# Perceiver layer on eight cores: filler matmuls left out, weight scales taken another way, and the quantisation of the weights ordered anew

## The chip, the cores and the metric

The kernel runs on the 8 cores of one Trainium2 chip. Each core has five engines that run side by side and meet at semaphores: TensorE (PE, matrix products and its weight loads, PEld), VectorE (DVE), ScalarE (ACT), GpSimd (POOL) and SyncE (SP), which issues every DMA here. The time of a run is that of the slowest core, in microseconds (us). The batch of 64 is split, 8 sequences for each core; every core loads all weights, and the cores exchange nothing.

## What is computed

One perceiver layer in float32 on `x` [64, 32, 256] with a context `ctx` [64, 257, 256]:

```
x = x + xattn(layernorm(x), ctx)      # 16 heads of 64, causal: additive mask -10000
x = x + attn(layernorm(x))            # 16 heads of 16, causal
x = x + ffn(layernorm(x))             # gate and up 256 -> 704, down 704 -> 256

def fp4_quant_dequant(x):             # blocks of 16 along the last dimension
    scale = max(max(abs(block)) / 6.0, 1e-12)
    xn = block / scale
    return nearest of (0, .5, 1, 1.5, 2, 3, 4, 6) to |xn|, * sign(xn) * scale
def fp4_linear(x, w): return fp4_quant_dequant(x) @ fp4_quant_dequant(w).T
ffn(x) = fp4_linear(silu(fp4_linear(x, w_gate)) * fp4_linear(x, w_up), w_down)
```

The cross attention is causal, so 32 queries see 32 of the 257 context rows (with an additive mask, not an absolute one). The kernel computes only these, and proves at run time from bounds on the scores that the others have no weight; for inputs where the proof fails there is a second path, which does not run here.

## The kernel before, in words

**Tiling.** A core holds 8 sequences of 32 rows, 256 rows of `x`, as two tiles `t` of 128 partitions. Each stage is done for tile 0 and tile 1. A float32 matmul shows as two records in the trace, so "x32" for TensorE is 16 matmuls.

**Order.** The order of every engine is written out by hand at the end of its block, as a list of calls. Engines are strict queues: a call that waits holds all calls behind it. Three lists matter here, with the PE list that they feed.

**Loads.** SP issues keys, `xw_k` in four parts, `x`, half of the gate and up weights, `xw_q`, `xw_v`, the other half, the down weights; the rest later.

**Start.** PE first runs `keep_warm(q_bank(1, 1), 6)`, six products of the identity whose result nobody reads (line 765), then `project_k_as_loaded` (line 561), which takes the parts of `xw_k` as they land, transposes, `project_k(1)`, and `project_q(0)` (line 549), which waits for `xw_q`.

**Quantising the weights.** The three weight matrices lie in six pieces of 128 x 704, numbered 0 to 5. For each piece DVE finds the largest magnitude of each block (`top_w`, line 1186), the scale (`scale_w`, 1191), its inverse (`invert_w`, 1195) and the scaled weights (`units_w`, 1201). ACT squares them (`square_w`, 959). Rounding to the grid is two subtractions with the square as a base: on DVE as `lean_w` and `round_w` (both line 1206), or on POOL (lines 422 and 424) for the pieces in `POOL_PIECES`; for those ACT must also add a base first (`raise_to_base`, 954). POOL multiplies the rounded weights by their scale (`quantise`, 435). Pieces share two buffers: `units_w(i)` waits until piece i-2 is quantised. PE then transposes the pieces (`turn_weights`, 639) and ACT copies them out (`copy_weights`, 973).

**Second attention.** `norm_cross(t)` on DVE adds the residual (1258) and takes mean and variance, POOL's `root(1, t, t)` (394) gives one over the root, `normalise_a(t)` (274) applies it, PE transposes (`turn_axn`, 537), ACT copies (`copy_axn`, 987), and PE projects (`project_aqk`, 656). `spread_ak` (1002) and `copy_aq` (992) on ACT put keys and queries where `scores_a` (671, 677) reads them; DVE's `top_a` (1272) and `shift_a` (1277) and ACT's `exp_a` (1016) follow. POOL's `residual(t)` (455) adds the bias row for later.

**Feed-forward.** DVE normalises and quantises `x` (`centre_x` to `rescale_x`, with `sixth_x` at 1324), PE makes gate and up (716), ACT the silu, DVE and POOL quantise the hidden rows, PE transposes them (`turn_fh`, 734) and makes the down product (744). Before the down product of each tile stands `warm_down(t, 2)`, two more products of the identity (765). `bound_heads` (754, 755) and `bound_tops` (759, 760) belong to the proof.

## Time and profile before

| | |
|---|---|
| median of 3 runs | 100.69 us (100.13 to 101.5) |
| time of the profiled execution | 100.82 us |
| its span on the slowest core (core 3) | 99.1 us |
| spans of the eight cores | 94.0 to 99.1 us |
| busy, core 3: PE / PEld / DVE / ACT / POOL | 88.5 / 67.7 / 70.0 / 43.6 / 39.2 us |
| chain that ended last, core 3 | PE 70%, DMA 11%, DVE 7%, SPq 6%, ACT 2%, issue 2% |

How to read it. The span runs from the first to the last instruction of a core, and the time of the execution has 1.7 us more around it. "The granted clock" is the share of TensorE's full clock that the chip granted. The chain that ended last is followed back from the last instruction: at each step to what released it, or to the instruction before it on its own engine. In the timeline a row has the start and the duration in us, the engine, line and operation, what it writes and reads, the shape, a count, and in brackets the idle time before it with what ended it. Rows of a count above 1 are several instructions merged, and their duration is that of all. The profile took the slowest core, core 3, and every row is of it unless its group says otherwise.

### The profile page before, as it was taken

Reading aid. Unit: us, or ns where it says so; the run is one execution under the profiler, and the core shown is the slowest. Engines: PE = TensorE matmul, PEld = TensorE weight load, DVE = VectorE, ACT = ScalarE, POOL = GpSimd, SP = SyncE. Lnnn points to the kernel's source line nnn. Section 1 sums busy time; section 2 is a strip of 40 time slices with the busy share of each in tenths; the row PEclk is TensorE's granted clock in tenths of the full one; section 3 lists DMA queues with packets and bytes.
Section 4 is the critical chain, followed back from the end, with each engine's and each line's share of the span. In section 5 each row is a group of like instructions: output and inputs, shape, how many; then the busy total and the mean of one; then the engine's idle time right before and its main releaser. Section 6 shows DMA issues by size and latency. Waiting matters only on the chain.

```text
span 99.1 us, 2830 instructions; the slowest of 8 cores (94.0 to 99.1 us)
## 1 busy us (share of the span) xinstructions
PE 88.5 (89%) x1210; PEld 67.7 (68%) x1210; DVE 70.0 (71%) x142; ACT 43.6 (44%) x84; POOL 39.2 (40%) x59
## 2 busy tenths in 40 slices
PE   0199699999999999999989999989979999979990
PEld 0199599998956454698869797767636656756850
DVE  0007109968999989999878499869999776767213
ACT  0000099387040299835018789496521454330300
POOL 3003868999992006873216014502020069530000
PEclk9999999888888888888888888888888888888886
DMA  2979999992282764996500000000000000000101
GB/s 39 214 196 163 306 325 383 313 336 111 39 310 93 192 228 85 316 222 108 187 0 0 7 0 0 7 0 7 3 7 0 0 0 0 0 0 0 53 0 53
DMA packets 3025, 10.66 MB, mean 108 GB/s; under 512 B 320, under 2 KB 960, under 8 KB 2496
## 3 DMA queue, kind: packets, MB, share of 16 engines
q1 hardware_dynamic: 3008, 10.43, 36.1%
q8 instruction: 11, 0.18, 0.7%
q14 instruction: 6, 0.05, 0.3%
HBM read 10.17 MB, written 0.26 MB: 105 GB/s over the span
## 4 chain that ended last, share of the span: by engine, by line
PE 70%; DMA 11%; DVE 7%; SPq 6%; ACT 2%; issue 2%
PE bank L716 12%; DMA xwq<-xw_q 11%; PE bank L549 9%; PE bank L626 9%; PE bank L582 9%; PE bank L744 8%; PE bank L656 5%; PE bank L614 3%; SPq L328 3%; PE bank L600 3%; PE bank L663 2%; PE bank L639 2%; PE bank L537 2%; PE bank L734 2%; SPq L354 2%
## 5 line engine op out<-in xcount | busy, mean ns | idle before, releaser
L716 PE MATMUL bank<-guT,f_xqT 128*128 128x384 f32 (+1 forms) x32 | 12.0, 539 | 0.7 <-ACT f_xqT L1024 0.7
L1206 DVE SCALAR_TENSOR_TENSOR f_h<-f_hg,f_h 128x704 f32<-128x704 f32 x8 | 11.5, 1443 | 1.2 <-ACT f_hg L959 1.1
L394 POOL TENSOR_TENSOR ln_rstd<-ln_ve,neg_half 128x1 f32<-128x1 f32 x6 | 3.4, 564 | 21.5 <-DVE ln_ve L270 21.3
L422 POOL TENSOR_TENSOR f_h<-f_hg,f_h 128x704 f32<-128x704 f32 (+2 forms) x4 | 5.2, 1303 | 14.4 <-ACT f_hg L954 14.4
L716 PEld LDWEIGHTS bank<-guT,f_xqT 128*128 128x128 f32 x32 | 6.9, 222 | 5.0 <-issue 2.7
L582 PE MATMUL bank<-xwv,keysT 128*128 128x512 f32 x16 | 9.2, 713 | 0.0
L549 PE MATMUL bank<-xnT,xwq 128*128 128x128 f32 x64 | 9.0, 310 | 0.1
L626 PE MATMUL bank<-xwo,oT 128*128 128x256 f32 x32 | 8.9, 443 | 0.0
L549 PEld LDWEIGHTS bank<-xnT,xwq 128*128 128x128 f32 x64 | 8.6, 221 | 0.4 <-DMA xwq<-xw_q 0.3
L765 PE MATMUL bank<-ident 128*128 128x128 f32 x20 | 4.3, 384 | 4.6 <-issue 4.6
L626 PEld LDWEIGHTS bank<-xwo,oT 128*128 128x128 f32 x32 | 6.9, 222 | 2.1 <-issue 1.0
L266 DVE BATCH_NORM_STATS2 ln_stats<-x 128x6 f32<-128x256 f32 x6 | 2.6, 425 | 8.1 <-DMA x<-x 8.0
L744 PE MATMUL bank<-dnT,kT 128*128 128x256 f32 (+1 forms) x24 | 7.6, 460 | 0.7 <-ACT kT L1053 0.6
L765 PEld LDWEIGHTS bank<-ident 128*128 128x128 f32 x20 | 3.9, 287 | 4.6 <-issue 4.6
L978 ACT ACT_TABLE_LOAD x1 | 1.3, 1283 | 12.3 <-DMA xwk<-xw_k 12.3
L744 PEld LDWEIGHTS bank<-dnT,kT 128*128 128x128 f32 (+1 forms) x24 | 4.8, 219 | 2.6 <-ACT kT L1053 0.9
L424 POOL TENSOR_TENSOR f_h<-f_hg,f_h 128x704 f32<-128x704 f32 (+2 forms) x4 | 6.3, 1568 | 0.3
L1186 DVE TENSOR_REDUCE w_amax<-gu_raw 128x44 f32<-128x704 f32 x4 | 3.4, 866 | 4.0 <-DMA gu_raw<-w_gu 4.0
L561 PE MATMUL bank<-keysT,xwk 128*128 128x128 f32 x32 | 5.3, 326 | 0.8 <-DMA xwk<-xw_k 0.8
L435 POOL TENSOR_TENSOR gu_raw<-f_h,w_scale 128x704 f32<-128x704 f32 x4 | 5.5, 1385 | 0.9 <-DVE f_h L1206 0.8
L561 PEld LDWEIGHTS bank<-keysT,xwk 128*128 128x128 f32 x32 | 4.9, 239 | 1.2 <-DMA xwk<-xw_k 1.2
L435 POOL TENSOR_TENSOR dn_raw<-f_h,w_scale 128x704 f32<-128x704 f32 x2 | 2.8, 1387 | 7.1 <-DVE f_h L1206 7.1
(144 smaller groups left out, 190.0 us busy)
## 6 DMA issues: line engine op xcount, KB each, us to landing
slab<-ctx_rows SPq DMA_DIRECT2D x4, 514.0 KB, 5.3
gu_raw<-w_gu SPq DMA_DIRECT2D x2, 704.0 KB, 11.5
xwk<-xw_k SPq DMA_DIRECT2D x4, 256.0 KB, 6.0
xwq<-xw_q SPq DMA_DIRECT2D x1, 1024.0 KB, 10.6
xwv<-xw_v SPq DMA_DIRECT2D x1, 1024.0 KB, 13.1
xwo<-xw_o SPq DMA_DIRECT2D x1, 1024.0 KB, 6.3
sw<-sw_all SPq DMA_DIRECT2D x1, 1024.0 KB, 8.0
dn_raw<-w_dn SPq DMA_DIRECT2D x1, 704.0 KB, 15.9
```

The lines of the kernel that those rows point to most:

```text
L422: step(g.tensor_tensor(a, base, a, ALU.subtract))
L424: step(g.tensor_tensor(a, base, a, ALU.subtract))
L435: g.tensor_tensor(blocks(piece[i]), blocks(w_xn[:, i % 2, :]), spread(w_scale[:, i, :], FB), ALU.mult).then_inc(s_wq, 1)
L549: last = mm(to(t, half)[:, i * P:(i + 1) * P], w[:, k, j * P:(j + 1) * P], src[:, k, :], start=(k == 0), stop=(k == KD - 1))
L561: last = mm(kv_bank(0, half)[:, i * P:(i + 1) * P], wk[:, k, j * P:(j + 1) * P], keysT[:, k, 0:P], start=(k == 0 and i == 0), stop=(k == K ...
L582: last = mm(kv_bank(t, half), keysT[:, k, t * P:(t + 1) * P], wv[:, k, half * 512:(half + 1) * 512], start=(k == 0), stop=(k == KD - 1))
L626: last = mm(y_of(t), oT[:, t, j, :], wo[:, j, :], start=(j == 0), stop=(j == XP - 1))
L656: last = mm(to[:, j * P:(j + 1) * P], sw[:, w, k, j * P:(j + 1) * P], a_xnT[:, t, k, :], start=(k == 0), stop=(k == KD - 1))
L716: last = mm(to, f_xqT[:, n % T, k, :], guT[:, k, cols], start=(k == 0), stop=(k == KD - 1))
L744: last = mm(own(t, 0)[:, 0:D], f_hqT[0:m, t, c, :], dnT[0:m, c, :], start=(c == 0), stop=(c == FC - 1))
L765: mm(to[:, 0:P], ident[:], ident[:], start=True, stop=True)
L1206: return ve.scalar_tensor_tensor(out=a, in0=square, scalar=GRID_BASE, in1=a, op0=ALU.add, op1=ALU.subtract)
```

## The change

- **PE:** `keep_warm` and `warm_down` are gone: the six products at the start, the two before each down product. `down(1, 0)` now stands ahead of `bound_heads`.
- **Scales of weights:** `w_amax` has two entries for each block, filled once with 6e-12; `top_w` writes the first, and the scale is the maximum of the two. The division by six is gone from the scales and stands as a constant in the later factors (`UNITS`, the scale of the silu, `TOP ** -3`, `TOP ** -4`). `sixth_x` is gone.
- **Shares of rounding:** `POOL_PIECES` is (2, 4) and was (0, 3). DVE rounds 0, 1, 3 and 5. POOL's two steps have separate calls, `lean_w` and `round_w`, and other work may stand between them.
- **Order:** DVE prepares piece 4 before `watch_q` and rounds piece 5 before `top_a(0)`; ACT squares pieces 4 and 5 before `copy_axn(0)`, and `load_square` brings in a function table at the start; in the last stage two ACT copies and DVE's `lean_h(1, 0)`, `round_h(1, 0)` change places.

```diff
-    POOL_PIECES = (0, 3)
+    POOL_PIECES = (2, 4)
...
+                def lean_w(i):
+                    pool.wait_ge(s_wg, i + 1)
+                    step(g.tensor_tensor(w_xn[:, i % 2, :], w_xg[:, i % 2, :], w_xn[:, i % 2, :], ALU.subtract))
+
                 def round_w(i):
-                    pool.wait_ge(s_wg, i + 1)
-                    to_grid(w_xg[:, i % 2, :], w_xn[:, i % 2, :])
+                    step.sync()
+                    step(g.tensor_tensor(w_xn[:, i % 2, :], w_xg[:, i % 2, :], w_xn[:, i % 2, :], ALU.subtract))
...
-                round_w(0)
                 quantise(0)
                 quantise(1)
-                round_w(3)
+                lean_w(2)
+                round_w(2)
                 quantise(2)
                 quantise(3)
                 root(1, 0, 0)
+                lean_w(4)
+                root(1, 1, 1)
+                round_w(4)
+                quantise(4)
                 square_top_q()
-                root(1, 1, 1)
                 residual(0)
                 residual(1)
-                quantise(4)
                 quantise(5)
...
                 pe.wait_ge(s_ident, 1)
-                keep_warm(q_bank(1, 1), 6)
...
                 turn_fh(0, 0)
-                warm_down(0, 2)
                 down(0, 0)
...
                 turn_fh(1, 0)
-                warm_down(1, 2)
                 turn_fh(1, 1)
+                down(1, 0)
                 bound_heads()
-                down(1, 0)
                 down(1, 1)
...
+                load_square()
                 square_wk()
...
                 exp(0)
+                square_w(2)
                 copy_v(0)
-                square_w(2)
                 exp(1)
+                square_ctx(0)
                 square_w(3)
-                square_ctx(0)
                 copy_o(0)
+                copy_v(1)
                 square_ctx(1)
-                copy_v(1)
+                square_w(4, False)
                 copy_o(1)
+                raise_w(4)
                 square_ctx(2)
+                square_w(5)
                 copy_axn(0)
                 spread_ak(0)
                 copy_aq(0)
                 copy_axn(1)
                 copy_av(0)
-                square_w(4)
-                square_w(5)
                 exp_a(0, 0)
...
-                    link(("w", i), ve.tensor_reduce(w_amax[:, i, :], blocks(piece[i]), AX_X, ALU.max,
+                    link(("w", i), ve.tensor_reduce(w_amax[:, i, :, 0:1], blocks(piece[i]), AX_X, ALU.max,
                                                     apply_absolute_value=True))
...
-                    link(("w", i), ve.tensor_scalar(w_scale[:, i, :], w_amax[:, i, :], 1.0 / 6.0, 1e-12, ALU.mult, ALU.max))
+                    link(("w", i), ve.tensor_reduce(w_scale[:, i, :], w_amax[:, i], AX_X, ALU.max))
...
-                def sixth_x(n):
-                    t = n % T
-                    after(("x", n))
-                    link(("x", n), ve.tensor_scalar(fx_amax[:, t, :], fx_amax[:, t, :], 1.0 / 6.0, None, ALU.mult))
...
+                step(ve.memset(w_amax[:], TOP * LEAST))
...
-                lean_w(2)
-                round_w(2)
+                lean_w(3)
+                round_w(3)
+                top_w(4)
+                scale_w(4)
+                invert_w(4)
+                units_w(4)
                 watch_q()
-                top_w(4)
                 top_w(5)
-                scale_w(4)
                 norm_cross(0)
-                invert_w(4)
+                scale_w(5)
+                invert_w(5)
                 normalise_a(0)
-                units_w(4)
+                units_w(5)
                 norm_cross(1)
-                scale_w(5)
                 normalise_a(1)
-                invert_w(5)
-                units_w(5)
+                lean_w(5)
+                round_w(5)
                 top_a(0)
                 shift_a(0)
-                lean_w(4)
-                round_w(4)
                 turn_a(0, 0)
                 turn_a(0, 1)
-                lean_w(5)
-                round_w(5)
```

**Where instructions come to stand.** POOL, from the last two products with a scale before the second attention (line 435, in the changed kernel 443) on. Line 394 (398) is the root, 475 (483) is `square_top_q`, 455 (463) is `residual`, 432 and 436 are the new `lean_w` and `round_w`. Before:

```order
L435 TENSOR_TENSOR gu_raw<-f_h,w_scale 128x704 x2
L394 TENSOR_TENSOR ln_rstd<-ln_ve,neg_half 128x1
L475 TENSOR_TENSOR b_q<-b_q 128x8
L394 TENSOR_TENSOR ln_rstd<-ln_ve,neg_half 128x1
L455 TENSOR_TENSOR a_res<-x,bo_rows 128x256 x2
L435 TENSOR_TENSOR dn_raw<-f_h,w_scale 128x704 x2
```

Now:

```order
L443 TENSOR_TENSOR gu_raw<-f_h,w_scale 128x704 x2
L398 TENSOR_TENSOR ln_rstd<-ln_ve,neg_half 128x1
L432 TENSOR_TENSOR f_h<-f_hg,f_h 128x704
L398 TENSOR_TENSOR ln_rstd<-ln_ve,neg_half 128x1
L436 TENSOR_TENSOR f_h<-f_hg,f_h 128x704
L443 TENSOR_TENSOR dn_raw<-f_h,w_scale 128x704
L483 TENSOR_TENSOR b_q<-b_q 128x8
L463 TENSOR_TENSOR a_res<-x,bo_rows 128x256 x2
L443 TENSOR_TENSOR dn_raw<-f_h,w_scale 128x704
```

A subtraction over 704 columns now stands directly behind each of the two roots.

ACT, from `copy_o(1)` (949, in the changed kernel 948) to `exp_a(0, ...)` (1016, 1018). Line 983 (985) is `square_ctx(2)`, 987 (989) is `copy_axn`, 1002 (1004) is `spread_ak(0)`, 992 (994) `copy_aq(0)`, 959 (957) is `square_w`, 953 is `raise_w(4)`. Before:

```order
L949 COPY oT<-bank 128x4x8x32
L983 ACTIVATE slab,b_ctx<-slab 128x1028
L987 COPY xnT<-bank 128x256
L1002 ACTIVATE oT<-bank,head_rows 128x8x32 x4
L992 ACTIVATE a_qT<-bank 128x256
L987 COPY xnT<-bank 128x256
L1011 COPY a_v<-bank 128x16x16
L959 ACTIVATE f_hg<-f_h 128x704 x2
L1016 ACTIVATE probs<-probs 128x256 x2
```

Now:

```order
L948 COPY oT<-bank 128x4x8x32
L953 ACTIVATE f_hg<-f_hg,grid_base 128x704
L985 ACTIVATE slab,b_ctx<-slab 128x1028
L957 ACTIVATE f_hg<-f_h 128x704
L989 COPY xnT<-bank 128x256
L1004 ACTIVATE oT<-bank,head_rows 128x8x32 x4
L994 ACTIVATE a_qT<-bank 128x256
L989 COPY xnT<-bank 128x256
L1013 COPY a_v<-bank 128x16x16
L1018 ACTIVATE probs<-probs 128x256 x2
```

The square of piece 5 now stands ahead of `copy_axn(0)`.

DVE, from `units_w` of piece 4 or 5 through the second normalisation to `top_a(0)` and `shift_a(0)`. Before:

```order
L1191 TENSOR_SCALAR w_scale<-w_amax 128x44
L274 TENSOR_SCALAR xn<-x,ln_mv,ln_rstd 128x256
L1195 RECIPROCAL w_inv<-w_scale 128x44
L1201 SCALAR_TENSOR_TENSOR f_h<-dn_raw,w_inv 128x704
L1272 TENSOR_REDUCE a_max<-bank 128x16
L1277 TENSOR_TENSOR probs<-bank,a_max 128x512
L1206 SCALAR_TENSOR_TENSOR f_h<-f_hg,f_h 128x704 x2
```

Now:

```order
L1209 SCALAR_TENSOR_TENSOR f_h<-dn_raw,w_inv 128x704
L1266 TENSOR_TENSOR x<-bank,x 128x256
L270 BN_STATS ln_stats<-x 128x6
L272 BN_AGGR ln_mv<-ln_stats 128x2
L274 TENSOR_SCALAR ln_ve<-ln_mv 128x1
L278 TENSOR_SCALAR xn<-x,ln_mv,ln_rstd 128x256
L1214 SCALAR_TENSOR_TENSOR f_h<-f_hg,f_h 128x704 x2
L1280 TENSOR_REDUCE a_max<-bank 128x16
L1285 TENSOR_TENSOR probs<-bank,a_max 128x512
```

The two roundings (line 1206, now 1214) of piece 5 come ahead of `top_a(0)`, and `units_w(5)` (now 1209) ahead of `norm_cross(1)` (now 1266).

## Rows read from the trace of the kernel before

**Rows 1.** Span and mean granted TensorE clock of each core.

```profile
core 0: 96.0 us, clock 0.945
...
core 3: 99.1 us, clock 0.844
...
core 5: 94.0 us, clock 1.000
```

**Rows 2.** The chain that ended last, core 3: start, duration, what.

```profile
6.94 10.59 DMA xwq<-xw_q
...
43.81 6.52 PE bank L626 x24
...
51.06 2.42 PE bank L656 x16
...
60.21 0.26 PE bank L671 x2
...
91.59 0.54 PE bank L765 x4
```

**Rows 3.** Timeline of PE at the start, core 3.

```profile
4.62 2.93 PE L765 MATMUL bank<-ident 128*128 128x128 f32 x12 [4.62 <-issue]
7.34 2.97 PE L561 MATMUL bank<-keysT,xwk 128*128 128x128 f32 x16
...
13.51 3.74 PE L549 MATMUL bank<-keysT,xwk 128*128 128x128 f32 x32
```

**Rows 4.** The same timeline, core 0.

```profile
15.72 3.76 PE L549 MATMUL bank<-keysT,xwk 128*128 128x128 f32 x32
```

**Rows 5.** Groups by line: count, busy us, mean ns, idle before.

```profile
L1206 DVE SCALAR_TENSOR_TENSOR f_h<-f_hg,f_h 128x704 f32<-128x704 f32 x8 | 11.5, 1443 | 1.2 <-ACT f_hg L959 1.1
...
L1191 DVE TENSOR_SCALAR w_scale<-w_amax 128x44 f32<-128x44 f32 x6 | 4.3, 713 | 0.0
```

**Rows 6.** Timeline of DVE.

```profile
33.25 0.18 DVE L1191 TENSOR_SCALAR w_scale<-w_amax 128x44 f32<-128x44 f32 x1
...
38.66 3.99 DVE L1206 SCALAR_TENSOR_TENSOR f_h<-f_hg,f_h 128x704 f32<-128x704 f32 x2
...
47.09 0.41 DVE L1258 TENSOR_TENSOR x<-bank,x 128x256 f32<-128x256 f32 x1
...
49.04 0.41 DVE L274 TENSOR_SCALAR xn<-x,ln_mv,ln_rstd 128x256 f32<-128x256 f32 x1 [0.34 <-POOL ln_rstd L394]
49.36 0.89 DVE L1201 SCALAR_TENSOR_TENSOR f_h<-dn_raw,w_inv 128x704 f32<-128x704 f32 x1
...
52.33 0.81 DVE L274 TENSOR_SCALAR xn<-x,ln_mv,ln_rstd 128x256 f32<-128x256 f32 x1 [0.57 <-POOL ln_rstd L394]
...
57.19 1.81 DVE L1206 SCALAR_TENSOR_TENSOR f_h<-f_hg,f_h 128x704 f32<-128x704 f32 x2
...
67.93 0.18 DVE L1324 TENSOR_SCALAR fx_amax<-fx_amax 128x16 f32<-128x16 f32 x1
```

**Rows 7.** Timeline of POOL.

```profile
27.57 2.73 POOL L435 TENSOR_TENSOR gu_raw<-f_h,w_scale 128x704 f32<-128x704 f32 x2
37.93 1.68 POOL L422 TENSOR_TENSOR f_h<-f_hg,f_h 128x704 f32<-128x704 f32 x1 [7.63 <-ACT f_hg L954]
...
51.74 0.55 POOL L394 TENSOR_TENSOR ln_rstd<-ln_ve,neg_half 128x1 f32<-128x1 f32 x1 [2.57 <-DVE ln_ve L270]
52.26 1.46 POOL L455 TENSOR_TENSOR a_res<-x,bo_rows 128x256 f32<-128x256 f32 x2
```

**Rows 8.** Timeline of ACT.

```profile
50.63 0.37 ACT L987 COPY xnT<-bank 128x256 f32<-128x256 f32 x1 [4.72 <-PE bank L537]
...
55.10 1.47 ACT L959 ACTIVATE f_hg<-f_h 128x704 f32<-128x704 f32 x2
57.30 0.72 ACT L1016 ACTIVATE probs<-probs 128x256 f32<-128x256 f32 x2 [0.73 <-DVE probs L1277]
57.93 1.55 ACT L1002 ACTIVATE oT<-bank,head_rows 128x256 f32<-128x256 f32 x4
```

69 lines of the change are left out of this document (36 added, 33 removed).

## The prediction, made before the changed kernel ran

> **What bounds the kernel now.** I read the spans of the cores first. The slowest core has a mean granted clock of 0.844 and a span of 99.1 us, core 5 at 1.000 has 94.0 [rows 1]: the time is that of a core with slow TensorE, so the sums are made on core 3. Its chain of waits comes next. It waits for `xw_q` until 17.53 [rows 2]; from there to the transposes of the second attention it is TensorE almost without a gap, and TensorE again at the end. So on this core work of DVE, ACT and POOL has slack as long as it comes before TensorE asks for it. `project_out`, 24 records from 43.81 to 50.33 [rows 2], marks two such moments: its first third, tile 0, is done at 46.0, the rest, tile 1, at 50.33. Then the timelines of DVE, POOL and ACT between 46 and 61, where TensorE asks them most often.
>
> Two things show in the timelines. **DVE and POOL hold each other up.** `normalise_a(0)` took 0.41 with POOL idle, `normalise_a(1)` took 0.81 while POOL did `residual(0)`, and ended 0.13 after it [rows 6, 7]. Two roundings of 704 columns took 1.81 with POOL idle and 3.99 beside POOL's subtractions [rows 6, 7]. And POOL goes from one instruction to the next at once: `residual(0)` starts at 52.26 as the root ends, ahead of the normalisation at 52.33 that waited for the same root. The Trainium skill (SBUF — State Buffer, "SBUF: two separate sides") says that the two engines share a port pair under an exclusive lock: a DVE instruction that uses both ports or has two SBUF inputs, and a GpSimd one, wait for each other's whole instruction. By that rule the trace agrees: 0.81 against 0.41.
>
> **The change, part by part.** The profiled execution took 100.82, 0.13 above the median of 100.69.
>
> *Start.* The six products ran from 4.62, 12 records in 2.93, 0.244 each; `project_k(1)` took 3.74 for 32, 0.117 each [rows 3]. That ratio is that of TensorE's two levels, 1.2 and 2.4 GHz. The 16 records from 7.34 took 2.97, so some 9 were slow (9 x 0.244 + 7 x 0.117 = 3.0) and the clock rose near 9.4, 4.8 after the first product. Without them the first product is at about 7.3. If the rise comes as much later, at 12.1, 20 slow records are through by then and 12 fast ones end near 13.6, 0.3 later than before. `project_k(1)` then ends at 17.55 instead of 17.25 [rows 3], and its two transposes (0.2) reach past the 17.53 at which `xw_q` lands. I take **+0.3**. Bounds: 0 (the clock rises early, the parts of `xw_k` and `xw_q` hide it) and +2.2: on core 0 `project_k(1)` ended at 15.72 + 3.76 = 19.48 [rows 4], with the transposes 2.2 after 17.53. `load_square` moves a table load off ACT's first square; ACT then waits for TensorE instead, 0.
>
> *DVE up to `norm_cross(0)`.* Before, this started at 47.09 [rows 6], 1.1 after its input. New in front of it: one more pair of roundings (1.8) and inverse and units of piece 4 (0.4 + 0.9), 3.1. Gone: the scale took 0.713 on average, 0.18 in the row with POOL idle [rows 5, 6], 4.3 - 6 x 0.18 = 3.2 in all; a reduction over 88 elements reads one tensor and is not held, I take 0.18. Gone too are the holds of the 704-wide roundings, 11.5 - 8 x 0.9 = 4.3 [rows 5], of which 0.7 lie later, so 3.6, and 1.1 of waiting for ACT [rows 5]. New holds: with POOL's sums of `bound_weights` between them, units and roundings of pieces 0 and 1 alternate with POOL; I walked through them one by one and get 3.0, and 0.4 for `units_w(2)` and a softmax division. 47.09 + 3.1 - 3.2 - 3.6 - 1.1 + 3.4 = 45.7, just ahead of 46.0. So DVE waits for TensorE, and `norm_cross(0)` starts at 46.05. Worth nothing by itself; the cover is 0.3.
>
> *The second normalisation.* From the start of `norm_cross(0)` to the end of its root are 1.92, as before: 47.97. POOL's next is `lean_w(4)`, 1.68 wide as in [rows 7], and its input is ready (`raise_w(4)` is over near 46). It holds `normalise_a(0)` until 49.65, end 49.75; TensorE needs it at 50.33. Then `units_w(5)`, 0.85, to 50.55. ACT's queue now has `square_w(5)`, which waits for it, ahead of `copy_axn(0)`: 0.7 to 51.25, and the copy starts there, not at 50.63 [rows 8]: **0.6 late**, and `project_aqk(0)` runs 51.7 to 54.1, not 51.06 to 53.48 [rows 2]. `norm_cross(1)` starts behind `units_w(5)`, its root ends at 52.4, POOL's `round_w(4)` follows at once for 1.68, and `normalise_a(1)` ends at 54.2: transposes at 54.25 instead of 53.48, **0.8 late**. POOL goes on with `quantise(4)`, 1.4 (half of [rows 7]'s 2.73), to 55.6. Behind it DVE's `lean_w(5)` to 56.35 and, after `square_top_q`, `round_w(5)` to 57.35, both now ahead of `top_a(0)`, whose scores are there at 56.5 (54.25, and 2.25 for transposes, `project_av` and `scores_a` as before). Two softmax steps later, 1.35, `exp_a(0)` starts at 58.7 instead of 57.30, `spread_ak(1)` at 59.4 instead of 57.93 [rows 8], and `scores_a(1)` waits for it and `copy_aq(1)` until 61.3 instead of 60.21 [rows 2]. I take **+1.1**, which contains the 0.6 and 0.8. The two squares of 1.47 that ACT loses before `exp_a(0)` [rows 8] lay in its idle time, and pieces 4 and 5 are quantised earlier than TensorE asks. Bounds: 0 (nothing is held, below) and +3.
>
> *`sixth_x`.* 0.18 [rows 6] and a handover in the chain from the second attention to the gate product, **-0.2**; of tile 1 it is hidden behind gate and up.
>
> *Last stage.* The four records before `down(0, 0)` fill the time of ACT's copy: 0. Those before `down(1, 0)` are on the chain with 0.54 [rows 2], of which some 0.15 come back as a wait for the copy: **-0.4**. The roundings of tile 1 end later but well before 91, where TensorE asks for them: 0.
>
> Sum: +0.3 + 1.1 - 0.2 - 0.4 = +0.8, a profiled execution of 101.6 and, from the median, **101.5 us**.
>
> **Rivals.**
>
> *DVE comes late to `norm_cross(0)` (slower).* The cover is 0.3 us and rests on how DVE and POOL alternate in the first 12 us of weight work. Four roundings held like the pair in [rows 6], 1.1 each, are 4.4 where I have 1.6 in my 3.0: 2.8 more, 2.5 past the cover. Past 46.0 every microsecond goes through `normalise_a(0)`, `units_w(5)`, `square_w(5)` to `copy_axn(0)` undiminished. At half of it to all of it, 1.1 to 2.5, 1.8 in the middle: 100.7 + 0.8 + 1.8 = 103.3. For it: the chain is long and strict. Against it: POOL's sums get shorter with each halving.
>
> *The start stays slow.* If all cores of the slow kind start as core 0 did [rows 4], 2.2 replaces 0.3: 103.4. The skill has a rule that speaks against this change (TensorE: Matmul & The Clock Gate, "The HAM clock gate"): the low clock is the default, and activity releases it. The trace agrees with 0.244 against 0.117 a record. Against it: the slow products now run without a gap over the landings of `xw_k`, and core 0 spent its 2.2 with a span of only 96.0 [rows 1].
>
> *Nothing is held where it matters.* If DVE's normalisations get in ahead of POOL's wide subtractions and `square_w(5)` does not delay the copy, the middle costs 0, and -0.3 is left: 100.4. Against it: POOL's start at 52.26 ahead of DVE's 52.33 [rows 6, 7].
>
> *The clock rises (faster).* Less work for TensorE early on may leave the slow cores at 1.00 as core 5: 94.0 + 1.7 + 0.8 = 96.5. The same page of the skill says that a limiter takes a die to 13/16 once three cores run dense matmuls, by current. Against it: the products removed are about a twentieth of the 88.5 us of TensorE, and multiply an identity; the dense work that follows is the same.
>
> **How the numbers follow.** A measurement of this kernel tells about 2% from no change: 98.7 and 102.7. Chances: my forecast 0.47, DVE late 0.19, slow start 0.07, nothing held 0.19, the clock 0.08. The time is that of the likeliest, 101.5. The range reaches to "nothing held", less the 0.3 of the start and some scatter, and to both slower rivals: 99.7 to 103.4. Faster by over 2% is the clock alone, 0.08; slower by over 2% are the two slower rivals but for their low ends, and the upper end of the forecast, 0.26; within 2% the rest, 0.66.
>
> **What would show it.** Right: on a core near clock 0.84, `normalise_a(0)` and `normalise_a(1)` (now line 278) last over 1 us each beside POOL's lines 432 and 436; `copy_axn(0)` starts after `square_w(5)`; the six scale rows are 0.2 each; the scores of tile 1 start about 1 us later counted from the end of `project_out`; records of `project_k_as_loaded` are slow to 12 us. Wrong: `normalise_a` of 0.4, a DVE that reaches `norm_cross(0)` more than 0.5 after its input, `project_q` starting after 19 us, or no core with a clock below 0.9.

## The result: slower by 1.8%, and the profile after

The changed kernel took 102.45 us (median of 4 runs, 101.92 to 102.93), the kernel before beside it 100.81 (4 runs, 100.13 to 101.5). The ratio is 1.018, with an interval of 1.009 to 1.028: the changed kernel is slower, and whether by more than 2% stays open. Ratios compare executions in the faster of two states, medians and mean spans take in all of them, and the profiled execution of either kernel counts as the slower state. The time lies 0.95 above the forecast of 101.5 and inside its range. The profiled execution took 102.38, with a span of 100.6 on its slowest core.

The spans come first here too (core, span, mean granted TensorE clock of the changed kernel):

```profile
core 0: 98.5 us, clock 1.000
core 1: 100.6 us, clock 0.949
core 2: 99.2 us, clock 0.940
core 3: 99.8 us, clock 0.945
core 4: 98.1 us, clock 0.981
core 5: 97.4 us, clock 0.982
core 6: 98.0 us, clock 0.995
core 7: 93.9 us, clock 0.982
```

Before, the slowest core had clock 0.844 and core 5, at 1.000, was 5 us ahead of it [rows 1]. Now no core is below 0.940, and core 0, at 1.000, still needs 98.5. So what grew is the path that every core has in common. The change did not lift the clock, however: of 55 other executions of the kernel before, only four had a core below 0.9, and of five of the changed one none. The core at 0.844 belonged to the execution that was profiled, and not to the kernel. The page of the slowest core, core 1, shows where the time went (TensorE's busy tenths and granted clock in 40 slices of 2.5 us):

```profile
PE   0009899999694499999944999988895999977990
PEclk9999999999999669999997559999999999999999
```

TensorE has two holes, slices 13 and 14 (30 to 35 us) and 21 and 22 (50 to 55 us), and with each the granted clock falls (slices 14 and 15, 22 to 24). The second one is what the prediction called the second normalisation. TensorE there, core 1 (start, duration, what, count, idle time before with its releaser):

```profile
45.85 5.60 PE L636 MATMUL bank<-xwo,oT 128*128 128x256 f32 x24
52.88 0.44 PE L547 MATMUL bank<-ident,xn 128*128 128x128 f32 x2 [1.43 <-DVE xn L278]
54.76 3.78 PE L666 MATMUL bank<-xnT,sw 128*128 128x128 f32 x16 [1.44 <-ACT xnT L989]
```

`project_out` ends at 51.45; TensorE waits 1.43 for the normalised tile, transposes it, waits 1.44 for ACT's copy of it, and then runs `project_aqk(0)` in 3.78. The same stretch of a core of the kernel before that had the full clock there, core 4:

```profile
44.38 5.45 PE L626 MATMUL bank<-xwo,oT 128*128 128x256 f32 x24
50.63 0.44 PE L537 MATMUL bank<-ident,xn 128*128 128x128 f32 x2 [0.80 <-DVE xn L274]
51.53 2.05 PE L656 MATMUL bank<-xnT,sw 128*128 128x128 f32 x16 [0.46 <-ACT xnT L987]
```

From the end of `project_out` to `project_aqk(0)` that is 1.70 there and 3.31 now, 1.61 more: 0.63 in the first wait and 0.98 in the second. Both causes stand in the timelines of the changed kernel. DVE, core 1:

```profile
49.12 0.41 DVE L1266 TENSOR_TENSOR x<-bank,x 128x256 f32<-128x256 f32 x1
...
51.08 1.75 DVE L278 TENSOR_SCALAR xn<-x,ln_mv,ln_rstd 128x256 f32<-128x256 f32 x1
52.74 0.88 DVE L1209 SCALAR_TENSOR_TENSOR f_h<-dn_raw,w_inv 128x704 f32<-128x704 f32 x1
...
55.49 1.75 DVE L278 TENSOR_SCALAR xn<-x,ln_mv,ln_rstd 128x256 f32<-128x256 f32 x1 [0.67 <-POOL ln_rstd L398]
```

POOL, core 1:

```profile
50.48 0.56 POOL L398 TENSOR_TENSOR ln_rstd<-ln_ve,neg_half 128x1 f32<-128x1 f32 x1 [5.53 <-DVE ln_ve L274]
51.00 1.67 POOL L432 TENSOR_TENSOR f_h<-f_hg,f_h 128x704 f32<-128x704 f32 x1
...
55.42 1.67 POOL L436 TENSOR_TENSOR f_h<-f_hg,f_h 128x704 f32<-128x704 f32 x1
```

ACT, core 1:

```profile
45.98 0.79 ACT L957 ACTIVATE f_hg<-f_h 128x704 f32<-128x704 f32 x1 [1.10 <-DVE f_h L1209]
46.68 0.99 ACT L948 COPY oT<-bank 128x1024 f32<-128x1024 f32 x1
...
53.65 0.79 ACT L957 ACTIVATE f_hg<-f_h 128x704 f32<-128x704 f32 x1 [4.16 <-DVE f_h L1209]
54.35 0.35 ACT L989 COPY xnT<-bank 128x256 f32<-128x256 f32 x1
```

`normalise_a(0)` takes 1.75 for the work of 0.41 [rows 6]: POOL's `lean_w(4)` starts at 51.00, 0.08 ahead of it, and the normalisation ends 0.16 behind it. Then `units_w(5)` runs until 53.62, ACT's `square_w(5)` begins at 53.65, and `copy_axn(0)`, whose transposes were done at 53.32, gets its turn at 54.35.

Where did the rest go? The timelines of TensorE were cut at five landmarks, and each stage averaged over the eight cores of one profiled execution (us; "standing" is idle time that the rows put down to "issue", inside the second column):

| kernel | start of `project_q` | to end of `project_out` | of it standing | to `project_aqk(0)` | to `project_aqk(1)` | to `down(0, 0)` | to `bound_tops` |
|---|---|---|---|---|---|---|---|
| before | 18.5 | 30.4 | 0.25 | 1.46 | 4.63 | 28.7 | 9.7 |
| after | 19.4 | 30.6 | 1.5 | 3.20 | 5.30 | 28.1 | 9.3 |
| cores with full clock in that stage, before | | | | 1.70 | 4.63 | 27.98 | 8.96 |
| the same, after | | | | 3.31 (core 5: 2.52) | 4.59 | 28.10 or 27.68 | 8.91 |

The mean of the middle stages grew by 1.7 and 0.7, the first by 0.9. The last two columns fell, but only because more cores of the profiled execution of before had the low clock there; at full clock they changed by +0.12 and -0.05. The 28.10 is that of cores 0, 5 and 6, whose clock stayed up in `project_aqk(0)`. Cores 1, 4 and 7, whose clock fell there, take 27.68 and so have 0.42 of their loss back.

### The profile page after: what moved, and what is told of

Read it like the earlier page. It is cut to its first block, busy times and chain, and to the rows that moved or that the text cites. A ratio compares the mean times of both kernels' runs of the same rounds, so it can differ in the third digit from the quotient of the medians.

```text
span 100.6 us, 2790 instructions; the slowest of 8 cores (93.9 to 100.6 us)
## 1 busy us (share of the span) xinstructions
PE 80.1 (80%) x1190; PEld 61.0 (61%) x1190; DVE 68.1 (68%) x141; ACT 44.2 (44%) x85; POOL 40.6 (40%) x59
## 4 chain that ended last, share of the span: by engine, by line
PE 48%; DVE 22%; issue 9%; DMA 8%; ACT 7%; SPq 3%; POOL 1%; DVEq 0%
PE bank L559 11%; DMA xwk<-xw_k 8%; PE bank L726 8%; PE bank L754 7%; PE bank L592 5%; PE bank L666 4%; PE bank L610 3%; PE bank L571 3%; DVE b_q L1259 2%; PE bank L547 2%; DVE f_h L1209 2%; PE bank L673 2%; DVE f_h L1214 2%; DVE w_amax L1194 2%; ACT oT L1004 1%
## 5 line engine op out<-in xcount | busy, mean ns | idle before, releaser
L571 PE MATMUL bank<-keysT,xwk 128*128 128x128 f32 x32 | 6.8, 390 | 7.8 <-DMA xwk<-xw_k 7.8
L726 PE MATMUL bank<-guT,f_xqT 128*128 128x384 f32 (+1 forms) x32 | 9.9, 463 | 0.7 <-ACT f_xqT L1026 0.7
L1214 DVE SCALAR_TENSOR_TENSOR f_h<-f_hg,f_h 128x704 f32<-128x704 f32 x8 | 8.8, 1116 | 0.1
L957 ACT ACTIVATE f_hg<-f_h 128x704 f32<-128x704 f32 x6 | 4.7, 790 | 5.8 <-DVE f_h L1209 5.8
L666 PE MATMUL bank<-xnT,sw 128*128 128x128 f32 x32 | 5.8, 356 | 1.4 <-ACT xnT L989 1.4
L666 PEld LDWEIGHTS bank<-xnT,sw 128*128 128x128 f32 x32 | 5.3, 261 | 1.9 <-ACT xnT L989 1.7
L610 PE MATMUL bank<-kT,qT 64*32 64x32 f32 x256 | 3.1, 206 | 3.5 <-issue 3.5
L454 POOL TENSOR_TENSOR guT<-guT 128x512 f32<-128x512 f32 (+4 forms) x5 | 5.7, 1134 | 0.4
L980 ACT ACTIVATE guT<-xwk 128x2048 f32<-128x2048 f32 x1 | 1.9, 1912 | 8.5 <-DMA xwk<-xw_k 8.5
L278 DVE TENSOR_SCALAR xn<-x,ln_mv,ln_rstd 128x256 f32<-128x256 f32 x4 | 4.7, 1169 | 1.0 <-POOL ln_rstd L398 0.9
```

The source lines that it names most:

```text
L454: step(g.tensor_tensor(heads[:, :, 0:w], heads[:, :, 0:w], heads[:, :, w:2 * w], ALU.add))
L571: last = mm(kv_bank(0, half)[:, i * P:(i + 1) * P], wk[:, k, j * P:(j + 1) * P], keysT[:, k, 0:P], start=(k == 0 and i == 0), stop=(k == K ...
L610: last = mm(q_bank(t, half)[q, j * SQ:(j + 1) * SQ], qT[rows, t, j, q], kT[rows, t, j, q], start=False, stop=(j == XP - 1), tile_position= ...
L666: last = mm(to[:, j * P:(j + 1) * P], sw[:, w, k, j * P:(j + 1) * P], a_xnT[:, t, k, :], start=(k == 0), stop=(k == KD - 1))
L726: last = mm(to, f_xqT[:, n % T, k, :], guT[:, k, cols], start=(k == 0), stop=(k == KD - 1))
L1214: return ve.scalar_tensor_tensor(out=a, in0=square, scalar=GRID_BASE, in1=a, op0=ALU.add, op1=ALU.subtract)
```

## The experiments

One time of this kernel is the slowest of eight cores, and it scatters by 2%. Beside it I give the mean span of the eight cores, averaged over all runs of a kernel, with its standard error; it separates about 0.5 us. The kernel before has 95.6 ± 0.13 (44 runs) with a median time of 100.7, the changed one 98.14 ± 0.17 (5 runs), 102.5. Difference: +2.6 in the mean. Runs were taken in batches, and the kernel before, run in three of them, had means of 95.46, 95.74 and 95.14: a difference between kernels of different batches can be off by as much. Leaving out the executions with a core below clock 0.9 lowers the mean of the kernel before by 0.1, that of `start_warm` by 0.1 and those of `mid_slab`, `ctx_late` and `slab_late` by 0.3 to 0.4, and no other. The name of each run stands with its measurement.

**All of the middle in the order of before.** Four moves in the changed kernel, one each for POOL and DVE and two for ACT:

```diff
 POOL
                 root(1, 0, 0)
-                lean_w(4)
+                square_top_q()
                 root(1, 1, 1)
+                residual(0)
+                residual(1)
+                lean_w(4)
                 round_w(4)
                 quantise(4)
-                square_top_q()
-                residual(0)
-                residual(1)
                 quantise(5)
 ACT
-                square_w(4, False)
                 copy_o(1)
-                raise_w(4)
+                square_w(4)
                 square_ctx(2)
-                square_w(5)
                 copy_axn(0)
 ...
                 copy_av(0)
+                square_w(5)
                 exp_a(0, 0)
 DVE
                 normalise_a(1)
-                lean_w(5)
-                round_w(5)
                 top_a(0)
                 shift_a(0)
                 turn_a(0, 0)
                 turn_a(0, 1)
+                lean_w(5)
+                round_w(5)
```

> The changed kernel with the order around the second normalisation put back: POOL does both roots, square_top_q and both residuals ahead of lean_w(4), round_w(4), quantise(4); ACT squares piece 4 behind copy_o(1) and piece 5 behind copy_av(0); DVE rounds piece 5 behind turn_a(0, 1). Theory M (the middle costs): normalise_a(0) is back at 0.4 us and normalise_a(1) at 0.8, TensorE idles under 0.9 us ahead of the transposes of tile 0 instead of 1.4, project_aqk(0) lasts 2.05 us on every core, and the time falls from 102.4 to 100 or less, since the shorter scales and rounding on DVE stay. Rival S (the start costs, by slow TensorE and late transposes): the time stays at 102 or above, and only the rows of the second attention get shorter.

Measured (`mid_all`): 99.58 (10 runs), ratio 0.995 (0.986 to 1.004), mean span 95.39 ± 0.17. The stage to `project_aqk(0)` is 1.29 on average, the next 4.56, and the 16 records of `project_aqk(0)` take 2.05 on all eight cores. One forecast missed: the wait ahead of the transposes was to be under 0.9, and it is 1.48, 1.20 and 0.92 on cores 1, 4 and 7, where TensorE did not stand still earlier and comes the sooner. So 2.75 of the mean hang on the order in the middle. That is more than the whole difference between the two kernels: the rest of the change is worth something, and other parts of it cost something.

**POOL's move alone.**

> The changed kernel with POOL alone in the order of before around the second normalisation: both roots, square_top_q and both residuals ahead of lean_w(4), round_w(4), quantise(4). ACT keeps square_w(5) ahead of copy_axn(0), DVE keeps the rounding of piece 5 ahead of top_a(0). Theory M splits the middle in two: from the end of project_out to the start of project_aqk(0), 3.31 us in the changed kernel and 1.70 in the one before (cores at full clock), 1.2 to 1.3 fall away with the hold of normalise_a(0), which goes from 1.75 to 0.4; normalise_a(1) goes from 1.75 to 0.8; project_aqk(0) is at 2.05 on most cores. Mean span of the cores 96.2 (changed kernel 98.1, all of the middle put back 95.4). Rival (ACT's square_w(5) sets the copy, and POOL's hold only fills its wait): the stretch stays above 3 and the mean span above 97.5.

Measured (`mid_pool`): 100.74 (10 runs), ratio 1.004 (0.998 to 1.009), mean span 96.10 ± 0.16. POOL's order alone gives 2.0 of the 2.75. The rows of core 0 of this kernel show what it mends and what it leaves:

```profile
43.54 2.00 PE L636 MATMUL bank<-xwo,oT 128*128 128x256 f32 x8
46.66 3.72 PE L636 MATMUL bank<-xwo,oT 128*128 128x256 f32 x16 [1.12 <-ACT oT L948]
50.47 0.44 PE L547 MATMUL bank<-ident,xn 128*128 128x128 f32 x2
52.35 2.05 PE L666 MATMUL bank<-xnT,sw 128*128 128x128 f32 x16 [1.44 <-ACT xnT L989]
```

The wait for the normalisation is gone, and with a single wait of 1.44 left, the clock stays up: 2.05 for the 16 records. The copy behind `square_w(5)` is still late, and so is `copy_o(1)` behind `square_w(4)`, 1.12. Cores that neither stood still nor lost the clock show the steps without the scatter. From the start of `project_q` to that of `project_aqk(0)` such cores take 32.75 in the changed kernel (cores 0, 2 and 6; 31.76 on core 7), 31.4 to 31.5 here, and 30.43 or less with all of the middle put back; before it was 30.4 to 31.6.

**ACT's moves alone.**

```diff
-                square_w(4, False)
                 copy_o(1)
-                raise_w(4)
+                square_w(4)
 ...
-                square_w(5)
                 copy_axn(0)
```

> The changed kernel with ACT alone put back: square of piece 4 behind copy_o(1), square of piece 5 behind copy_av(0). POOL's subtractions stay behind the roots and hold both normalisations at 1.75. Theory M: the stretch from the end of project_out to project_aqk(0) falls from 3.31 to about 1.8 to 2.2 (0.44 of transposes and 0.46 of copy behind a wait of 1.4 less what units_w(5) and the square took, 1.44), the clock stays up for project_aqk(0), and the mean span is 96.5 to 97. Rival (POOL's hold is what costs): the stretch stays near 3 and the mean span above 97.5.

Measured (`mid_act`): 103.46 (4 runs), ratio 1.033 (1.019 to 1.046), mean span 99.81 ± 0.24: 1.7 above the changed kernel, where my theory had it below 97. Number and direction were wrong. Core 0 of it:

```profile
45.75 2.54 PE L636 MATMUL bank<-xwo,oT 128*128 128x256 f32 x11
51.10 0.69 PE L547 MATMUL bank<-ident,xn 128*128 128x128 f32 x2 [2.81 <-DVE xn L278]
52.25 3.79 PE L666 MATMUL bank<-xnT,sw 128*128 128x128 f32 x16 [0.46 <-ACT xnT L989]
...
58.15 0.79 ACT L957 ACTIVATE f_hg<-f_h 128x704 f32<-128x704 f32 x1
...
58.97 1.82 DVE L1213 SCALAR_TENSOR_TENSOR f_h<-f_hg,f_h 128x704 f32<-128x704 f32 x2 [3.50 <-ACT f_hg L957]
60.71 0.68 DVE L1279 TENSOR_REDUCE a_max<-bank 128x16 f32<-128x512 f32 x1
...
62.26 0.63 PE L649 MATMUL bank<-ident,gu_raw 128*128 128x128 f32 x4 [1.62 <-POOL dn_raw L443]
```

The copies are on time now (0.46), TensorE is through `project_out` earlier, and so it waits longer for the same held normalisation, 2.81 in one piece; the clock falls as before. That is the hold of 1.34 on top of the 1.48 of `mid_all`. Even so the two stretches together, from `project_q` to `project_aqk(0)`, take 32.0 on cores 0, 2, 4 and 7, 0.7 less than in the changed kernel. The loss comes behind them. DVE still has `lean_w(5)` ahead of `top_a(0)`; it waits 2.5 to 3.6 on all eight cores for the `square_w(5)` that ACT now does after `copy_av(0)`, and so `top_a(0)` starts at 60.71, 2.0 after its scores were done. POOL's `quantise(5)` comes late by the same wait, and TensorE waits 1.6 to 1.8 for `dn_raw` on all eight cores, a wait that neither kernel had. The stage to `down(0, 0)` takes 29.7 in the mean instead of 28.1, which is nearly the whole loss of 1.7; the stage before it, at the low clock on more of its length, has another 0.7. So ACT's order goes with DVE's: `mid_all` has the same order of ACT, with DVE's rounding out of the way, and no such wait. ACT's and DVE's moves together, with POOL's order as changed, were not run.

**DVE's move alone.**

> The changed kernel with one edit: DVE's lean_w(5) and round_w(5) stand behind the two turn_a of tile 0 and not ahead of top_a(0). Theory (the prediction's third delay is real, 0.3 of its 1.1): the exponentials and scores_a(1) start earlier, the start of project_aqk(0) stays where it is in the changed kernel (3.31 us behind the end of project_out, 2.05 to 3.8 long), and the mean span of the eight cores falls from 98.1 to about 97.6; time 101.5 to 102.3. Rival (the delay is hidden, since TensorE has the second tile's products to do): nothing moves, mean span 98.1, time 102.5. Rival (as with ACT's order alone: DVE's order is only worth something with POOL's): worse than the changed kernel, mean span over 98.5.

Measured (`mid_dve`): 102.57 (4 runs), mean span 97.95 ± 0.33, against 98.14. These runs tell no difference, and neither do they exclude the 0.5 that was forecast. In the rows, the stage from `project_aqk(1)` to `down(0, 0)` is 27.68 on all eight cores of this kernel. In the changed one it is 28.10 on the cores whose clock stayed up, and 27.68 on cores 1, 4 and 7, whose clock had fallen. So the delay is 0.4 on the first kind and hidden on the second.

**Work for TensorE in both waits.** Ten products of the identity ahead of `turn_axn(0)`, and ten ahead of `project_aqk(0)`, in the changed kernel:

```diff
                 project_out(1)
+                keep_warm(own(0, 1), 5)
                 turn_axn(0)
+                keep_warm(own(0, 1), 5)
                 project_aqk(0)
```

> The changed kernel with five products of the identity ahead of turn_axn(0) and five ahead of project_aqk(0), where TensorE idles 1.4 us twice. All waits stay. Theory C (the waits cost twice: once as idle time, and once because TensorE's clock falls to the low level behind them): project_aqk(0), 3.78 us on the slowest core of the changed kernel and 2.05 on core 0, is 2.05 on every core that is not throttled, and the time falls by 1 to 2 us to 100.5 to 101.5. Rival (the clock falls for another reason, or its cost is taken up by later waits for DVE and ACT): the time stays within 0.4 of 102.4.

Measured (`mid_fill`): 102.67 (4 runs), ratio 1.020 (1.011 to 1.028), mean span 97.59 ± 0.06, 0.55 below the changed kernel. The time, forecast at 100.5 to 101.5, missed. Core 0:

```profile
47.61 1.28 PE L776 MATMUL bank<-ident 128*128 128x128 f32 x10
49.20 0.44 PE L547 MATMUL bank<-ident,xn 128*128 128x128 f32 x2 [0.32 <-DVE xn L278]
49.48 1.28 PE L776 MATMUL bank<-ident 128*128 128x128 f32 x10
51.09 2.05 PE L666 MATMUL bank<-xnT,sw 128*128 128x128 f32 x16 [0.33 <-ACT xnT L995]
```

`project_aqk(0)` takes 2.05 on all eight cores, and `project_aqk(1)` follows 4.58 to 4.60 later on all, where the changed kernel has 5.3 to 6.8 on five. So the low clock behind the two waits is a consequence of TensorE being idle in them; it costs a core up to 2.2, and the mean some 0.55 to 0.7. The same waits without the filler brought the clock down on six of eight cores of `start_warm` and seven of `mid_dve` too. In the profiled execution the time did not fall with the mean, since core 5, at 101.9, stood still for 3.98 somewhere else (below); the other seven are at 95.1 to 97.8. For the other three executions, whose slowest cores took 100.5 to 101.3, there is no trace.

**The products at the start, put back into the changed kernel and taken out of the one before.**

```diff
                 pe.wait_ge(s_ident, 1)
+                keep_warm(q_bank(1, 1), 6)
 
                 project_k_as_loaded()
```

> The changed kernel with the six products of the identity at the start put back, nothing else. Theory M: their absence costs 0.3 us, so 102.1, and the cores on which the second attention runs slowly are as many as before. Rival S: the time falls by over 1 us to about 100.9, since project_q starts 1 to 2 us earlier on the slow cores.

> The kernel before without the six products at the start, nothing else. Theory M: 0.3 us more than the kernel before, 101.1. Rival S: 1.5 us more, 102.3. By the bound of the prediction's term it lies between 0 and 2.2 more.

Measured: put back (`start_warm`), 101.07 (10 runs), mean span 97.16 ± 0.16, 0.98 ± 0.23 less than without. That is nearer to Rival S (100.9) than to Theory M (102.1). Taken out of the kernel before (`old_no_start`), 100.92 (10 runs), mean 96.12 ± 0.28, +0.54 ± 0.3. Put into the kernel with the mended middle (`mid_warm`, next), 94.36 against 95.39, -1.03 ± 0.27, between two batches. Three comparisons of one sign: the removal costs 0.5 to 1.0, and 0.3 is at the low end of the second alone. The rows agree. `project_q` starts at 18.64 in the mean of the seven profiled kernels that have the products and at 19.50 in the seven that have not, 0.85 ± 0.24 later.

**The mended middle and the start products together.**

> The changed kernel with the whole middle put back and the six products at the start as well, so what is kept of the change is: scales from a maximum of two, no sixth_x, POOL rounding pieces 2 and 4, no warm_down, the last stage. If the start products are worth what they were in the changed kernel (mean span of the cores 98.1 without, 97.2 with them), the mean span goes from 95.4 to 94.4 and the time from 99.6 to 98.8: faster than both kernels. Rival (the slowest core is set by the stall of TensorE inside the scores, which gets longer when the scores come earlier): the mean span falls and the time stays at 99.6.

Measured (`mid_warm`): 98.40 (10 runs, 97.31 to 100.37), ratio 0.988 (0.977 to 0.999), mean span 94.36 ± 0.21. It is faster than both kernels, if only just than the one before, as the interval ends at 0.999. What is left of the change in it are the scales, the rounding shares, the order up to the second attention and the last stages, and these are worth 1.2 in the mean; no run takes them apart. They show ahead of `project_out`: in the kernel before TensorE waited 0.9 to 1.7 for `oT` on six of eight cores, here 0.2 on two. DVE hands ACT its pieces earlier, so `copy_o` comes earlier. About half of it comes back as a longer wait for the normalisation, up to 1.48 where it was 0.80. From `project_q` to `project_aqk(0)` cores at full clock that never stood still take 30.3 on average, where they took 31.1, and from there to `down(0, 0)` 32.3 instead of 32.6.

**The last stage of the kernel before, without its eight products.**

```diff
-                warm_down(0, 2)
                 down(0, 0)
 ...
-                warm_down(1, 2)
                 turn_fh(1, 1)
```

> The kernel before without the eight products that warm TensorE ahead of the two down projections. The prediction's term: the four records ahead of down(0, 0) lie in TensorE's idle time, those ahead of down(1, 0) are on the chain with 0.54 less 0.15, so the mean span of the cores falls by 0.4 (95.6 to 95.2), time 100.3. Rival (the idle time they fill lets the clock fall at the end): down runs at the low clock in part, 32 records at up to 0.24 instead of 0.12, the span grows by up to 1 us, time 101 to 101.7. Rival (they fill a wait on both tiles): no difference within 0.2.

Measured (`old_no_down`): 99.22 (6 runs) against 100.26 (11 runs beside it), mean span 94.64 ± 0.26 against 95.14 ± 0.13, so -0.5 ± 0.3. The rows are sharper than the times: `down(0, 0)` starts 27.97 after `project_aqk(1)` with and without its four products, and from there to `bound_tops` are 8.60 on all eight cores instead of 8.96 (at full clock). The term of the prediction, 0 and -0.4, is right for this edit. But the changed kernel takes 8.91 for that stage. Core 4 of it:

```profile
90.92 0.88 PE L744 MATMUL bank<-ident,f_hq 128*128 128x128 f32 x6
92.03 1.56 PE L754 MATMUL bank<-dnT,kT 128*128 128x256 f32 x6 [0.24 <-ACT kT L1057]
93.53 0.24 PE L764 MATMUL bank<-ones,b_sum 128*8 128x1 f32 x4
93.64 0.19 PE L765 MATMUL bank<-pair_rows,b_q 128*8 128x2 f32 x2
93.75 1.76 PE L754 MATMUL bank<-dnT,kT 128*128 128x256 f32 x6
```

And the same place on core 4 of the experiment:

```profile
86.90 0.88 PE L734 MATMUL bank<-ident,f_hq 128*128 128x128 f32 x6
87.71 0.25 PE L754 MATMUL bank<-ones,b_sum 128*8 128x1 f32 x4
87.82 0.19 PE L755 MATMUL bank<-pair_rows,b_q 128*8 128x2 f32 x2
88.02 3.05 PE L744 MATMUL bank<-dnT,kT 128*128 128x256 f32 x12
```

The change moves `down(1, 0)` ahead of `bound_heads`. The six small products of `bound_heads`, some 0.2 to 0.3, used to lie in the wait for ACT's copy; now the wait of 0.24 is bare, and they are on the path behind it. The 0.36 that the removal wins is given back by 0.31.

**What makes single cores stand still.** TensorE stands still inside `scores` on some cores, "issue" in the rows: nothing that the profile shows releases it. Core 1 of the changed kernel:

```profile
24.13 1.17 PE L610 MATMUL bank<-kT,qT 64*32 64x32 f32 x114
26.25 0.29 PE L610 MATMUL bank<-kT,qT 64*32 64x32 f32 x14 [0.94 <-issue]
...
30.39 0.97 PE L610 MATMUL bank<-kT,qT 64*32 64x32 f32 x91
33.97 0.66 PE L610 MATMUL bank<-kT,qT 64*32 64x32 f32 x37 [2.60 <-issue]
```

These 3.5 us, and 2.2 of low clock in `project_aqk(0)`, put core 1 above the others, though it started `project_q` 3.3 before core 0; the profiled execution of the kernel before had it on core 5 alone, 1.83 and 0.17, which was a fast core anyway. The change does not bring it: the kernel before without its start products had a standstill of over 1 us on five cores, and without the last eight on four. So the slowest core is partly drawn by lot. Among the transfers beside `scores` are two parts of the context slab, 514 KB each. The next kernel issues them after both `scores`, and is otherwise `mid_warm`:

```diff
-                sp.wait_ge(s_s, 1)
-                load_slab(0)
-                load_slab(1)
                 sp.wait_ge(s_s, 2)
                 sp.dma_start(flat(wo[:]), xw_o.rearrange("p k n -> p (k n)")).then_inc(l_wo, 16)
+                load_slab(0)
+                load_slab(1)
```

> mid_warm, and SP issues the first two context slabs (0.5 MB each) behind the second scores and behind xw_o, not behind the first scores. TensorE stands still inside the scores for up to 4.0 us on some cores of each kernel and for none on others, released by nothing that the profile shows, while the slabs are loading. Theory F (its instructions are fetched by DMA and queue behind the slabs): the standstill of over 0.5 us in the second scores is gone on all eight cores, and the time falls by 1.5 to 2.5 us, since the slowest core is always one with a long standstill. Rival (it has nothing to do with these loads, or only moves to the next fetch): standstills of 2 to 4 us remain on some cores, in the scores or behind them, and the time is within 0.5 of mid_warm.

Measured (`mid_slab`): 104.82 (4 runs), mean 99.18 ± 0.21. Inconclusive: TensorE waited 3.4 to 5.6 for `oT` on seven cores (1.24 on core 6), as ACT's squares of the slab stood ahead of `copy_o` and waited for the late slab. The second `scores` have a standstill of 1.28 to 1.83 on five cores and none on three; `mid_warm` had 1.83 to 2.92 on three and none on five. The next pair takes ACT's wait out of the way, once without and once with the late loads:

```diff
                 exp(1)
-                square_ctx(0)
                 square_w(3)
                 copy_o(0)
                 copy_v(1)
-                square_ctx(1)
                 copy_o(1)
                 square_w(4)
+                square_ctx(0)
+                square_ctx(1)
                 square_ctx(2)
```

> The control for slab_late: mid_warm with ACT's square_ctx(0) and square_ctx(1) behind square_w(4), the loads where they were. Their sums are read only late in the program, so I expect mean span 94.4 as mid_warm, time 98.4 (97.3 to 100.4), and standstills of TensorE inside the second scores of 1.8 to 3 us on some cores as there. Rival: copy_o starts earlier, since ACT is free earlier: mean span 94.0.

> ctx_late, and the two loads of the context slab issued only when both scores are done, so that they are not under way beside the scores. Theory (the standstills inside the scores come of the heavy transfers beside them, fetches of instructions among what is held up): the standstills fall below 0.3 us on nearly all cores, the slowest core comes down to the mean, the mean span to 93.5 to 94 and the time to 95.5 to 97.5. Rival (the standstills have another cause, such as the fetch of instructions after a wait, whatever else moves): they stay at 1 to 3 us on some cores, time as ctx_late, 98.4. Rival (later slabs delay what reads them or the loads of weights behind them): time above 99, with TensorE or ACT waiting for a DMA after 45 us.

Measured: `ctx_late` 98.64 (5 runs, mean span 94.75 ± 0.47), `slab_late` 99.85 (5 runs, 94.81 ± 0.24): the same mean, and no gain, so my number for `slab_late` missed. `ctx_late` also shows that the order in the middle does not by itself keep the clock up: after a wait of 1.48 for the normalisation and one of 0.46 for the copy, the clock fell on cores 2, 4, 5 and 6 (`project_aqk(0)` 2.75 to 3.68), while four cores of `mid_warm` kept it through the same waits. But the standstills moved with the transfers. With the loads early they lie inside the second `scores`, at 28.0 to 30.4 on core 0 and 30.6 to 33.2 on core 7. With the loads late four cores have one of over 1 us inside `attend(1)`, between 40 and 46 us, and two still have one of 1.28 in `scores`. Core 4 of `slab_late`:

```profile
42.30 0.79 PE L623 MATMUL bank<-probsT,v 32*64 32x32 f32 x57
45.97 0.96 PE L623 MATMUL bank<-probsT,v 32*64 32x32 f32 x71 [2.88 <-issue]
```

The DMA view of that core from 43.5 to 44.0, inside this gap (queue: packets, MB, share of 16 engines):

```profile
q1 hardware_dynamic: 40, 0.15, 89.3%
q8 instruction: 1, 0.02, 11.7%
```

The queue `q8 instruction` moves a packet of 16,384 bytes every 3 to 18 us, 11 in a span. In half-microsecond steps from 20 to 48 us, on all eight cores of four kernels (before, after, `ctx_late`, `slab_late`), there are thirteen standstills of over 1 us, and each of them ends 2.4 to 3.0 us after the start of the half microsecond in which a packet of this queue moved: 28.5 and 31.03 on core 5 of before, 31.0 and 33.97 on core 1 of after, 43.5 and 45.97 here. The ten of over 1.5 us come behind a pause of 7 to 9 us between packets, though such pauses occur without a standstill too. All fourteen profiles have 56 such standstills, and each ends 1.24 to 1.61 after the end of a packet of this queue.

The place says more than the time. Counted from TensorE's first product, 49 of the 56 stand ahead of the 360th matmul record, three ahead of the 233rd and four (those of `slab_late` in `attend`) ahead of the 614th. The distances, 127 and 254 records, are one and two times the same number. In the rows of core 1 above, the first gap stands behind 114 records of the two `scores` and the second behind 219 (114 + 14 + 91). In every kernel that has the twelve records of the start products the same two gaps stand behind 102 and 207, twelve earlier. So the place is set by how many instructions TensorE has had, and not by what it computes there.

So the reading is that TensorE has run out of instructions, and goes on a fixed time after the next ones are fetched. Shown are the tie in time, the fixed count, and that it is a later one of these places that is hit when the transfers come later; that the transfers make the fetch late is inferred, and no run took the fetch away. The Trainium skill (Trainium Architecture — The Big Picture, "The software stack") says that at load the streams are moved into each engine's instruction memory. The trace shows that loading does not end there: 11 packets of the instruction queue, 0.18 MB, move while the kernel runs.

## Why the prediction was right or wrong

The sum was +0.8, the measured difference of the medians 1.6. The direction, the mechanisms of the middle and the range held. That the time came within 1 us of the forecast is in part luck: the middle and the start were priced 1.9 to 2.4 too low together, and a gain that the sum did not have, with a slowest core that lay nearer to the mean, took most of it back. Point by point:

- **The core to reckon on: wrong, and the root of much of the rest.** The sum was made on a core with clock 0.84, whose TensorE comes late everywhere, and so found cover: "TensorE needs it at 50.33". No core of the profile after has that clock, one of the signs the prediction itself named as "wrong", and only four of 55 other executions of the kernel before have a core below 0.9. On a full-clock core TensorE asks sooner than DVE delivers (0.80 of waiting on core 4 before). There POOL's hold of 1.34 counts in full: the wait for the normalisation is 0.10 in `mid_pool` and 1.43 with the hold, and 1.48 in `mid_all` and 2.81 with it in `mid_act`.
- **DVE up to `norm_cross(0)`, costed 0: mis-described, right in size.** On core 1 it starts at 49.12, about 1.4 after the first third of `project_out` (45.85 and a third of 5.60), so the sign "more than 0.5 after its input" came out wrong. But it was late on the full-clock cores of before too, and `mid_warm`, with all the new work of DVE in it, has a mean 1.2 below before. So the chain cost nothing that can be seen; it freed ACT earlier and took away TensorE's wait for `oT`, a gain that the prediction did not have. From the start of `project_q` to `norm_cross(0)`, undisturbed cores took 27.1 to 28.2 before and take 27.1 or less after.
- **The price of a scale, 0.18: 0.24 measured.** The reduction over 88 elements takes 239 ns on average (line 1199, 6 of them), against 713 [rows 5]. The 704-wide roundings have a mean of 1116 instead of 1443 ns [rows 5]; the four beside POOL's sums took 4.34 in all, of which at 0.9 each some 0.7 is hold. That is less than the rival "DVE late" needed.
- **The second normalisation, +1.1: the mechanism right in each of its holds, the size wrong.** `normalise_a` takes 1.75 twice beside POOL, `copy_axn(0)` stands behind `square_w(5)`. The stretch to `project_aqk(0)` grew by 1.6 at full clock where the sum had 0.6. Not foreseen was what came of it: two waits of 1.4 so close together that the granted clock fell on five of eight cores, another 0.7 to 2.2 on each of these and 0.7 in the mean. Neither forecast nor range had that term. The scores of tile 1, which were to start about 1 later counted from the end of `project_out`, start 12.8 behind it instead of 10.8 on cores 0 and 6. The third delay, DVE's `lean_w(5)` ahead of `top_a(0)`, is worth nothing in the times and at most 0.4 in the rows, against the 0.3 by which it raised the term. The Trainium skill (TensorE: Matmul & The Clock Gate, "The HAM clock gate") says that the low clock is the default and that activity releases it. The prediction weighed this for the start only; the five cores that fell to half behind the two waits agree with it here too.
- **A wait not in the sum.** ACT's `square_w(4)` ahead of `copy_o(1)` holds `project_out(1)` up by 0.6 to 1.1 on four cores of the profile after. The prediction dealt with the same pattern for piece 5 and passed over it for piece 4.
- **The start, +0.3: mis-sized.** Three pairs of kernels give 0.5 to 1.0, the starts of `project_q` 0.85. The bound of +2.2 held. The prediction let the clock rise at 12.1, on the ground that slow products would run without a gap over the landings of `xw_k`. In the profile after it rose for good at 12.4 to 18.5, 15.0 in the mean of the eight cores, and the cores with gaps were late: core 0 waited 1.93 and 1.10 for parts of `xw_k` and rose at 18.2, core 1 waited 0.28 and rose at 13.1. The sign "`project_q` starting after 19 us" came out on cores 0, 2 and 6, but three cores of the kernel before had it too (19.1 to 20.3).
- **`sixth_x`, -0.2: not seen.** At full clock the stage from `project_aqk(1)` to `down(0, 0)` went from 27.98 to 28.10; with DVE's order mended it is 27.67, so the 0.2 lies in the 0.3 that all the edits of that stage give together, and was not isolated.
- **Last stage, -0.4: right for the removal, wrong for the change.** 8.96 to 8.60 with the removal alone, 8.91 with the change, because of `bound_heads`, an edit of two lines in the diff that the sum did not count.
- **The rivals.** "Nothing is held" fell with the rows of 1.75. "The clock rises" did not come true: the cores near 0.84 are gone from the profile, but the kernel before hardly ever had them either, and full-clock cores took 98. "Slow start" as a whole fell; the start is between forecast and rival.

Added up in the mean span: start +1.0, middle +2.75, everything else -1.2, together +2.6, as measured. This closes by construction, since the three are the steps from the changed kernel over `mid_all` and `mid_warm` to the kernel before; with the start as the kernel before has it, +0.5, the sum is +2.1. The time grew by less, 1.6 in the median, as the slowest core lay 3.4 above the mean of the eight before and lies 2.6 above it now.

## What to carry to other kernels

Reckon a reordering on the core for which the engine in question is fastest as well as on the slowest one: cover that a slow core has is not there on the others. An instruction moved ahead in one engine's queue is paid for by what is queued behind it and by whatever its engine locks out. Orders that belong together must be moved together. POOL's order alone gave 2.0 here. ACT's alone cost 1.7, as DVE's queue still waited for what ACT now did later; ACT's and DVE's on top of POOL's gave 0.7. Where two waits of TensorE come close together, look at the granted clock behind them, and when a filler is taken out, look at what else of small work could fill its place before moving that away.
